# A Mamba-2 layer with a LoRA mixture: SiLU of a conv tile one step later, conv tiles dealt out anew, y transposed in the x bank

## The diff under test

The SiLU of a step's conv tiles moves from the end of that step on ScalarE to the next step, right behind the gate's SiLU. The tiles are dealt out over the steps anew: the pair is now x1 3 with b in step 1, C is done in step 2, and the first x0 tile in step 3 alone. y is transposed into `ps_x`, so the opening of the next sum in `ps_y` no longer waits for `yt_lo`; it is ordered by `ysum_done`, and the transposes of y wait for the next step's xs.

```diff
-TILE_STEPS = [[("x1", 2)], [("x1", 3)], [("b", 0)], [("c", 0), ("x0", 0)],
-              [("x0", 1)], [("x0", 2), ("x0", 3)], [("x1", 0)], [("x1", 1)]]
+TILE_STEPS = [[("x1", 2)], [("x1", 3), ("b", 0)], [("c", 0)], [("x0", 0)], [("x0", 1)],
+              [("x0", 2), ("x0", 3)], [("x1", 0)], [("x1", 1)]]
...
 # TensorE, open_sum
-                    pe.wait_ge(yt_lo_done, done(b, g, s, 1))
+                    if not (isinstance(g, int) and g == 0 and s == 0):
+                        pe.wait_ge(ysum_done, gate_step(b, g, s - 1))
                     for t in range(HT):
                         nc.tensor.matmul(ps_y[:, chunk(t)], dx[:, h, t, chunk(c)], ident[:, :], is_transpose=True,
                                          start=(t == 0), stop=False, skip_group_check=True)
...
 # TensorE, body
                             if s == CHUNKS:
-                                pe.wait_ge(conv_done, tile_no(b, g, 3, 0, False) - b)
+                                pe.wait_ge(conv_done, tile_no(b, g, 2, 0, False) - b)
...
                         pe.wait_ge(y_done, done(b, g, s))
+                        if not is_last(last_group, s):
+                            pe.wait_ge(xs_done, done(b, g, s + 1))
                         for t in range(HT):
-                            last = nc.tensor.transpose(ps_y[:, chunk(t)], y[:, chunk(t)], ident[:, :])
+                            last = nc.tensor.transpose(ps_x[:, chunk(t)], y[:, chunk(t)], ident[:, :])
...
 # ScalarE
-                    return {4: [(0, 0, tile_no(b, g, 3, 1, last) - b, 2)], 5: [(0, 1, tile_no(b, g, 4, 0, last) - b, 2)],
+                    return {4: [(0, 0, tile_no(b, g, 3, 0, last) - b, 2)], 5: [(0, 1, tile_no(b, g, 4, 0, last) - b, 2)],
...
-                first_silu(HALF_0_TILES + 1)
                 n = tile_no(b, 0, 0, 0, False)
                 hi_tile(n % 2, 16 * (n // 2 + 1))
+
+                def late_silu(g, s, last):
+
+                    steps = LAST_TILE_STEPS if last else TILE_STEPS
+                    if s == 0:
+                        all_drained = g * (len(RING_G) - STEPS) + (b * (RING_B - GROUPS * STEPS) + len(RING_PRO) - 1)
+                        silu_conv(TILE_STEPS[-1][-1], all_drained, (tile_no(b, 0, 0, 0, False) - 1) % 2)
+                        return
+                    for i, tile in enumerate(steps[s - 1]):
+                        silu_conv(tile, drained(b, g, ("tile", s - 1, i), last), tile_slot(b, s - 1, i, last))
...
                             silu_gate(ring_no(b, g, ("gate", s), last), ring_slot(b, ("gate", s), last), (s + 1) % 2)
+                            late_silu(g, s, last)

                         act.wait_ge(y_turned, done(b, g, s))
-                        nc.scalar.activation(yt_hi[:, :, :].rearrange("p t i -> p (t i)"), ps_y[:, :],
+                        nc.scalar.activation(yt_hi[:, :, :].rearrange("p t i -> p (t i)"), ps_x[:, :],
                                              ACT.Copy).then_inc(yt_hi_done, 1)
...
                         hi_next(g, s, last)
-                        for i, tile in enumerate(steps[s]):
-                            silu_conv(tile, drained(b, g, ("tile", s, i), last), tile_slot(b, s, i, last))
...
 # VectorE
                         dve.wait_ge(yt_hi_done, done(b, g, s))
-                        nc.vector.tensor_tensor(yt_lo[:, :, :].rearrange("p t i -> p (t i)"), ps_y[:, :],
+                        nc.vector.tensor_tensor(yt_lo[:, :, :].rearrange("p t i -> p (t i)"), ps_x[:, :],
                                                 f(yt_hi[:, :, :]).rearrange("p t i -> p (t i)"),
                                                 ALU.subtract).then_inc(yt_lo_done, 1)
```

## The computation

```python
# layer 1, on layernorm(x): x is (2, 512, 512); 128 heads of 64, 8 groups, state 128
zxbcdt = hidden_states @ in_proj_w.T
gate, xBC, dt = split(zxbcdt)                    # 8192, 8192 + 2*1024, 128 channels
xBC = silu(conv1d(xBC, conv_w, K=4) + conv_b)    # depthwise, causal
x, B, C = split(xBC);  dt = softplus(dt + dt_bias);  Adt = -exp(A_log) * dt
# state-space scan by chunks: within a chunk, and through the carried state
Y_diag = einsum('bhcij,bcjhd->bcihd', (C @ B^T) * exp(segment_sum(Adt)), x * dt)
Y_off  = einsum('bckhn,bchdn,bhck->bckhd', C, states, exp(cumsum(Adt)))
y = (Y_diag + Y_off + D * x) * silu(gate)
y = y * rsqrt(mean(y * y over each group) + eps) * norm_w
x = x + layernorm(y @ out_proj_w.T)
# layer 2, on layernorm(x): base linear map plus the top 2 of 28 rank-8 experts
x = x + layernorm(xf @ base_W.T + lora(xf))
```

## Where the time went without the edit

| | before |
|---|---|
| time, median of three | 1931.99 us |
| the profiled execution: its own time, its span | 1935.81 us, 1934.0 us |
| TensorE matmuls busy | 1774.6 us (92%) |
| ScalarE busy | 1512.6 us (78%) |
| VectorE busy | 1450.4 us (75%) |
| GpSimd busy | 1133.9 us (59%) |
| table loads of ScalarE before the decay (L934), before the gate (L829) | 128 and 128, 1283 ns each |

### Its profile

The page is one execution under the profiler, slowest core; times in us unless marked ns, Lnnn a source line. Parts: engine busy times, 40 slices in busy tenths (PEclk is TensorE's granted clock), DMA queues, the critical chain, the costliest instruction groups (busy, mean ns, idle before and its releaser), DMA issues.

```text
span 1934.0 us, 33050 instructions
## 1 busy us (share of the span) xinstructions
PE 1774.6 (92%) x10664; PEld 1362.3 (70%) x10792; DVE 1450.4 (75%) x1945; ACT 1512.6 (78%) x2278; POOL 1133.9 (59%) x840
## 2 busy tenths in 40 slices
PE   5799999999999999998677999999999999999876
PEld 3577777777777777766556777777777777777654
DVE  5668778787878777776667787877878777877765
ACT  3888888888888888887248888888888888888841
POOL 3366666566656666555334666666656676666551
PEclk9999999999999999999789999999999999999987
DMA  4112111212112211111221211222121121211110
GB/s 137 60 51 73 67 67 44 77 61 77 62 49 72 72 66 47 69 50 45 88 82 54 73 67 50 72 67 71 40 77 67 72 67 44 93 50 66 45 54 23
DMA packets 48827, 124.15 MB, mean 64 GB/s; under 512 B 15136, under 2 KB 15648, under 8 KB 40336
## 3 DMA queue, kind: packets, MB, share of 16 engines
q1 hardware_dynamic: 48784, 123.60, 18.7%
HBM read 120.39 MB, written 2.88 MB: 64 GB/s over the span
## 4 chain that ended last, share of the span: by engine, by line
ACT 33%; DVE 28%; issue 22%; PE 10%; DMA 3%; POOL 1%; DVEq 1%; ACTq 1%; SPq 1%; POOLq 0%
DVE conv L1224 14%; ACT L829 5%; ACT L934 4%; ACT mix_hi L944 4%; ACT decay L934 3%; ACT wg_hi L800 3%; DVE mix L1351 3%; DMA load_raw<-w_out 3%; ACT y_sq L1007 2%; ACT xs_hi L940 2%; PE ring L504 2%; ACT yt_hi L1002 2%; PE ring L505 2%; PE ring L506 2%; ACT conv L819 2%
## 5 line engine op out<-in xcount | busy, mean ns | idle before, releaser
L1224 DVE SCALAR_TENSOR_TENSOR conv<-ring,par,conv 128x511 f32<-128x511 f32 (+2 forms) x480 | 356.4, 746 | 55.9 <-ACT conv L819 44.3
L1129 POOL TENSOR_TENSOR y<-y_sum,gate 128x512 f32<-128x512 f32 x128 | 167.6, 1309 | 307.7 <-DVE y_sum L1381 285.5
L1069 POOL TENSOR_TENSOR tile_lo<-tile_raw,tile_hi 128x512 fp32r<-128x512 f32 x162 | 234.9, 1458 | 183.2 <-ACT tile_hi L792 183.2
L1351 DVE SCALAR_TENSOR_TENSOR mix<-decay,gram 128x1024 f32<-128x1024 f32 x128 | 236.1, 1844 | 77.5 <-ACT decay L934 77.1
L504 PE MATMUL ring<-xn_hi,tile_hi 128*128 128x512 f32 x648 | 274.3, 423 | 13.3 <-POOL tile_lo L1069 9.2
L1357 DVE TENSOR_TENSOR mix_lo<-mix,mix_hi 128x1024 bf16<-128x1024 f32 x128 | 197.0, 1539 | 84.9 <-ACT mix_hi L944 84.7
L506 PE MATMUL ring<-xn_hi,tile_lo 128*128 128x512 f32 x648 | 256.0, 395 | 0.0
L505 PE MATMUL ring<-xn_lo,tile_hi 128*128 128x512 f32 x648 | 255.0, 393 | 0.0
L504 PE MATMUL ring<-wg_hi,xn_hi 128*128 128x512 f32 x536 | 220.9, 412 | 4.7 <-POOL wg_lo L1077 3.1
L504 PE MATMUL ring<-wo_hi,yt_hi 128*128 128x512 f32 x512 | 216.3, 422 | 2.8 <-DVE yt_lo L1409 2.8
L825 ACT ACTIVATE x_cm<-conv 128x512 f32<-128x512 f32 x128 | 80.7, 631 | 175.5 <-DVE conv L1224 174.1
(11 more groups left out here) (180 smaller groups left out, 4506.0 us busy)
## 6 DMA issues: line engine op xcount, KB each, us to landing
tile_raw<-w_xbc SPq DMA_DIRECT2D x160, 256.0 KB, 2.6
load_raw<-w_gate SPq DMA_DIRECT2D x32, 1024.0 KB, 4.9
load_raw<-w_out SPq DMA_DIRECT2D x32, 1024.0 KB, 4.9
part<-x_in SPq DMA_DIRECT2D x2, 1024.0 KB, 5.7
rows_rhs<-cum_rows SPq DMA_DIRECT2D x128, 6.0 KB
rows_lhs<-cum_rows SPq DMA_DIRECT2D x128, 6.0 KB
load_raw<-w_base SPq DMA_DIRECT2D x2, 1024.0 KB, 4.9
x_cm<-x_in SPq DMA_DIRECT2D x2, 1024.0 KB, 5.2
```

Of the source, the lines that this page charges most:

```text
L1069: nc.gpsimd.tensor_tensor(tile_lo[:, slot, :], tile_raw[:, slot, :], f(tile_hi[:, slot, :]), ALU.subtract).then_inc(tile_lo_done, 1)
L1129: nc.gpsimd.tensor_tensor(y[:, :], y_sum[:, :], gate[:, s % 2, :], ALU.mult).then_inc(y_done, 1)
L1224: ins = nc.vector.scalar_tensor_tensor(out=total[:, d:SEQ], in0=ring[:, bank, 0:SEQ - d], scalar=par[:, o + 3 - d:o + 4 - d], in1=total[:, ...
L1351: nc.vector.scalar_tensor_tensor(out=mix[:, :, :], in0=decay[:, :, :], scalar=1.0, in1=gram[:, c:c + 1, :].to_broadcast([P, HALF_HEADS, P] ...
```

## Measured

The kernel now needs 3.0% more time.

The changed kernel takes 1990.33 us, the median of 4 runs (1989.45 to 1991.59), against 1931.83 us of the kernel before (4 runs, 1928.07 to 1933.4): a ratio of 1.0302, interval 1.0289 to 1.0315. That is 58.5 us slower, where 29 us faster was forecast.

A forecast was written before the change was run, and what follows sets the result against it. The prediction took TensorE to bound the kernel where the change acts. Of 44 us of waiting at the matmuls about two thirds, 29 us, were to go, with no other term in the sum, giving 1903 us, range 1882 to 1924.

The forecast's parts named there:

- the wait that the change took from TensorE: Transposes of dx tiles into the y bank wait for yt_lo: 44 waits, each shorter by up to 0.66 us, at most 29 us.
- VectorE and GpSimd keep their work: On VectorE and GpSimd: the change leaves their work as it is; no time was put on it in the sum.
- TensorE bounds the kernel where the change acts: Group from 1391 to 1498.4 us: TensorE busy 104.48 of 107.40 us, idle some 44 us over fifteen full-length groups.
- the 1 us that was netted for an earlier ScalarE: Steps in which TensorE waited: earlier ScalarE nets about 1 us, covering most of the rest of the wait for yt_lo.
- What ScalarE starts earlier it finishes earlier: ScalarE, busy 11.85 of 12 us in one step, no longer ends steps waiting for the convolution: 174.1 us over 93 waits.
- The way it was to end slower: ScalarE reaches yt_hi late, SiLU lengthens out product's wait in about half of 128 steps: about 40 us, 1943 us; chance 0.08.

## Looking back

### Why the prediction was wrong

The forecast was 1903 us, within 1882 to 1924 us; the kernel takes 1990.3 us.

Two things failed. The gain was mis-sized: the wait that the change took from TensorE was to give 29 us and gave 2.3. And a cost was put at nothing, with "VectorE and GpSimd keep their work": when these two do their work was left out, and that cost about 50 us.

**The main cause** is the order of two operations on VectorE and GpSimd that the SiLU's move turned round. In six of the eight steps of a group GpSimd makes tile_lo, the low part of the weights of the step's next projection, right behind the product y. VectorE makes the mix, the product of the decay and gram for the next step's scan, at about the same time. With the SiLU out of the way ScalarE's decay comes 0.7 to 2.5 us earlier against the step's y, and VectorE begins the mix 0.2 to 0.3 us ahead of GpSimd's tile_lo instead of 0.2 to 1.1 us behind it. The mix reads two operands from SBUF, as tile_lo does, and tile_lo ends only 1.1 us after the mix has ended: it takes 2.24 us, not 1.27. TensorE, which needs tile_lo for its next projection, stands still; its waits for it at the matmuls grew from 9.2 to 66.4 us. With only a wait added that keeps the mix behind tile_lo, the changed kernel took 1941.5 us against 1932.9 us of the kernel before, 8.6 us slower instead of 58.5: 49.9 of the 58.5 us are back. With the SiLU alone put back it took 1933.4 us. With the mix forced ahead of tile_lo in the kernel before, that one took 2057.1 us.

The Trainium skill, SBUF — State Buffer, section "Who interferes with whom", says that a VectorE instruction with two SBUF inputs contends with a GpSimd instruction that reads SBUF, and that the order of issue decides which of the two is blocked. The traces agree both ways: tile_lo takes 2.24 us behind a mix, and the mix takes 1.86 us instead of 1.25 where it begins 0.5 us into a tile_lo (steps 5 and 6 of the kernel before).

Step by step:

- **"TensorE bounds the kernel where the change acts": this was the first step that failed.** It was read from a busy share of 97% in one group, and its 44 us of idle time were counted over fifteen full-length groups; there are fourteen, some 41 us. The chain that ended last said otherwise. Of the kernel before, then of the changed one (share of the span by engine, then by line):

```profile
ACT 33%; DVE 28%; issue 22%; PE 10%; DMA 3%; POOL 1%; DVEq 1%; ACTq 1%; SPq 1%; POOLq 0%
```

```profile
PE 27%; issue 21%; DVE 20%; ACT 18%; POOL 12%; DVEq 1%; DMA 1%; SPq 0%; ACTq 0%; POOLq 0%
POOL tile_lo L1080 8%; PE ring L504 7%; PE ring L506 6%; PE ring L505 6%; DVE conv L1235 4%; DVE xs L1355 3%; DVE mix L1362 3%; ACT load_raw L809 2%; ACT mix_hi L947 2%; ACT L832 2%; ACT wg_hi L803 2%; DVE out_tmp L1266 2%; PE ps_s L687 2%; ACT wo_hi L815 2%; DVE y_sum L1392 1%
```

Before, ScalarE and VectorE held 61% of that chain and TensorE 10%: it was busy, and rarely the engine waited for. In the changed kernel tile_lo alone is 8%, and the projections behind it bring TensorE to 27%.
- **Two thirds of 44 us of waiting go, 29 us: the wait was real, and worth 2.3 us.** (The sum is 44 waits times 0.66 us; the 1 us that was netted for an earlier ScalarE does not enter it.) With y in the x bank alone in the kernel before, the dx transposes waited for yt_lo no longer, and the kernel took 1930.6 us against 1932.9. More than half of the wait came back ahead of the out product, as its wait for yt_lo grew from 2.8 to 27.2 us at the matmuls; and the rest, some 20 us, bought next to nothing. In the last step of a group the out product started 0.5 us earlier and the next y no earlier: VectorE's taps, state and y_sum run without a gap up to it.
- **What ScalarE starts earlier it finishes earlier, as it no longer ends a step by waiting for the taps: half right.** The 174.1 us of waiting for the taps did go. But the gain reached VectorE as an earlier mix, and that was the harm. What an earlier decay would start, and beside what, was not asked.
- **"VectorE and GpSimd keep their work": right in number, wrong in time, and this put the largest term at nothing.** The mean of tile_lo rose from 1458 to 1799 ns, while the mean of the mix fell from 1844 to 1565 ns. Both means were in the page before and lay well above the 1.25 to 1.3 us that each takes by itself; that VectorE and GpSimd already held each other up could be read there.
- **The way it was to end slower, the SiLU of 0.63 us ahead of yt_hi lengthening the out product's wait in half of the steps by 40 us in all, was not the main one.** That wait came to 28.6 us at the matmuls in the changed kernel and to 27.2 us with the x bank alone, so the SiLU adds little to it. The SiLU costs something elsewhere: behind a pair of tiles two of them, 1.14 us, stand in ScalarE's line, and in the step after a pair (steps 2 and 6 of a group) that line runs nearly without a gap to the scaling of the next conv tile. In step 6, before and then changed:

```profile
1450.80 0.77 ACT L819 ACTIVATE conv<-ring,par 128x512 f32<-128x512 f32 x1
```

```profile
1492.20 0.76 ACT L822 ACTIVATE conv<-ring,par 128x512 f32<-128x512 f32 x1
```

The scaling begins 10.34 us after y, which began at 1481.86 us, instead of 9.76 us after y at 1441.04 us, and 9.36 instead of 8.47 us after y in step 2 (medians). The two steps are longer by the same 0.58 and 0.89 us. They stay so when the mix is kept behind tile_lo; with the SiLU back they are as before. So the SiLU's move costs them their time by another way than the order of mix and tile_lo. That it is ScalarE's line is read from the traces; no run took it alone.
- **The new deal of the tiles was not in the sum, rightly:** the kernel with the new deal and the x bank took 1933.4 us, the one with the x bank alone 1930.6 us, 2.8 us apart. Step 1 is longer by its second tile and step 3 shorter by one.

What stays open is the remainder of 8.6 us that the changed kernel keeps when the mix is held back. By the distances of the steps a group then loses, against the kernel before, 1.5 us in steps 2 and 6 and gains 0.5 us in step 7 and 0.2 us in step 4, while steps 1 and 3, with their new deal, come out even. This was not tested by itself.

### What to carry to other kernels

Ask which engine is on the chain that ended last, not only which is busiest: here TensorE was 97% busy in a group and 10% of the chain, and when the 44 us of waiting of its dx transposes went, the kernel gained 2.3 us. Before an operation is let run earlier, look at what it releases and at what runs on the other engine at that moment. In this kernel an operation of VectorE with two SBUF operands met one of GpSimd that reads SBUF, and there the one whose result is waited for should begin first; a wait that keeps it so, which VectorE pays, bought back 49.9 us.

### What the hardware showed that was not expected

The two operations did not share the time evenly; the later one was stopped. In the last step of a group tile_lo began 0.22 us after the mix and ended 1.12 us after the mix's end, against 1.27 us for a tile_lo alone, so nearly the whole of its work came after the mix. The same holds for all 86 pairs of the changed kernel in which the two overlap: the mix took 1.33 to 1.43 us, tile_lo 2.24 to 2.27 us, and tile_lo ended 1.12 to 1.14 us after the mix. In the kernel before, where tile_lo began first, by 0.17 to 1.12 us, it took 1.27 to 1.31 us, and the mix ended 1.08 or 1.09 us after it, whenever it had begun. The loser is set by which begins first, and 0.1 us is enough: with the SiLU put back the mix of step 2 is that little ahead, and tile_lo takes 2.26 us. In the last step of a group the mix came 1.3 us earlier, took its 1.34 us and put 0.97 us on tile_lo; four such steps of 12 to 16 us in each group make most of the 3% by which the kernel became slower.

A table load need not cost its 1283 ns where ScalarE next waits: going into the last step but one of a group of the changed kernel the load for the decay had ended 2.6 us before the decay could begin, and in the kernel before it stood in the row between SiLU and decay. The number of loads was the same, 128 and 128.
